# Attention kernel: query and key biases moved off TensorE, output product in three fp32r parts, two score products swapped in each slot

## The diff under test

The biases of queries and keys no longer enter as a two-row matmul ahead of each projection. ScalarE adds them when it copies the high part out of PSUM (one instruction for each half, as a bias has one value for each partition), and VectorE adds them in the subtraction for the low part. The router's bias is added by VectorE, which now also moves the router's logits out of PSUM in place of ScalarE. The output product, a plain float32 product before, is made of three fp32r products; its weights are split like the others, and VectorE makes a low part of the attention's output. In each slot the transposed scores of the present item come first, and the scores of the next item after them. The loads at the start follow: biases come as columns, and the eight copies that placed split biases are gone.

```diff
-        names = ["sq", "sk", "sv", "cq", "ck", "cv"]
-        biased = ["sq", "sk", "cq", "ck"]
+        names = ["sq", "sk", "sv", "so", "co", "cq", "ck", "cv"]
...
+        split_in = {-3: 2, -2: 3, -1: 4, 2: 5, 3: 6, 6: 7}
...
+            def load_bias(n):
+                for i in range(DC):
+                    eng.dma_start(qk_bias[n][:, i:i + 1], b_dram[n].rearrange("(g c d) -> c g d", c=DC, d=HD)[i],
+                                  allow_slow_non_contiguous=True).then_inc(ld_bias, 16)
...
-            eng.wait_ge(bias_split, 1)
-            for k in range(len(biased)):
-                for part, t in enumerate((bias_high, bias_low)):
-                    eng.dma_start(bias_rows[32 * k + part:32 * k + part + 1, :].bitcast(F32),
-                                  t[k:k + 1, :].bitcast(F32)).then_inc(bias_placed, 16)
...
             def high_part(it, q, bk, ready, high):
                 eng.wait_ge(ready, done(it))
+                if it == 0:
+                    eng.wait_ge(ld_bias, 16 * DC * len(qk_bias))
...
-                a.activation(proj_hi[q][:, :, :].rearrange("p c t -> p (c t)"), misc[bk][:, :], ACT.Copy).then_inc(high, 1)
+                bias = qk_bias[("c" if is_cross(it) else "s") + q]
+                for i in range(DC):
+                    last = a.activation(proj_hi[q][:, i, :], misc[bk][:, i * S:(i + 1) * S], ACT.Identity, bias=bias[:, i:i + 1])
+                last.then_inc(high, 1)
...
-                            a.activation(tables.lg[:, it * ST:(it + 1) * ST, :],
-                                         misc[0][:, S:S + ST * E].rearrange("p (t e) -> p t e", e=E), ACT.Copy).then_inc(act_lg, 1)
...
-                            a.activation(ot[:, :, :].rearrange("p c t -> p (c t)"), misc[0][:, :], ACT.Copy).then_inc(act_ot, 1)
+                            a.activation(ot_hi[:, :, :].rearrange("p c t -> p (c t)"), misc[0][:, :], ACT.Copy).then_inc(act_ot, 1)
...
-                v.tensor_tensor(proj_lo[q][:, :, :].rearrange("p c t -> p (c t)"), misc[bk][:, :],
-                                proj_hi[q][:, :, :].rearrange("p c t -> p (c t)").bitcast(F32), ALU.subtract).then_inc(ready, 1)
+                bias = qk_bias[("c" if is_cross(it) else "s") + q]
+                for i in range(DC):
+                    last = v.scalar_tensor_tensor(
+                        out=proj_lo[q][:, i, :], in0=misc[bk][:, i * S:(i + 1) * S], scalar=bias[:, i:i + 1],
+                        in1=proj_hi[q][:, i, :].bitcast(F32), op0=ALU.add, op1=ALU.subtract)
+                last.then_inc(ready, 1)
...
+                    if p == 1 and there(norm - 1) and is_cross(norm - 1):
+                        it = norm - 1 - B
+                        eng.wait_ge(pe_lg, it + 1)
+
+                        wait(eng, act_m, 2 * done(now))
+                        v.tensor_tensor(tables.lg[:, it * ST:(it + 1) * ST, :],
+                                        misc[0][:, S:S + ST * E].rearrange("p (t e) -> p t e", e=E),
+                                        rb_row[:, :].unsqueeze(1).to_broadcast([P, ST, E]), ALU.add).then_inc(dve_lg, 1)
...
+                    if p == 4 and there(fin):
+                        eng.wait_ge(act_ot, done(fin))
+                        v.tensor_tensor(ot_lo[:, :, :].rearrange("p c t -> p (c t)"), misc[0][:, :],
+                                        ot_hi[:, :, :].rearrange("p c t -> p (c t)").bitcast(F32), ALU.subtract).then_inc(dve_ot, 1)
...
-                at = 32 * biased.index(w + q)
-                pe.matmul(dst, bias_rows[at:at + 2, i * P:(i + 1) * P], one_rows[at:at + 2, :], start=True, stop=False)
                 last = split_product(
                     dst, lambda a: w_hi[w + q][:, a, i * P:(i + 1) * P], lambda a: w_lo[w + q][:, a, i * P:(i + 1) * P],
-                    lambda a: hi[:, a, :], lambda a: lo[:, a, :], first=False)
+                    lambda a: hi[:, a, :], lambda a: lo[:, a, :])
...
+                    if there(now):
+                        weights(now, p)
                     if there(smax):
                         if smax == 0 and p == 0:
                             eng.wait_ge(const_copied, 16 * 2 * len(left))
                         scores(smax, p)
-                    if there(now):
-                        weights(now, p)
...
                             for t in range(ST):
                                 dst = misc[0][:, S + t * E:S + (t + 1) * E]
-                                pe.matmul(dst, ones_row[0:1, 0:P], rb_sb[:, :], start=True, stop=False)
...
-                            wait(eng, act_ot, done(fin))
+                            wait(eng, dve_ot, done(fin))
                             wait(eng, act_m, 2 * done(now))
...
+                            eng.wait_ge(dve_ot, done(fin))
+                            n = "co" if is_cross(fin) else "so"
                             for t in range(ST):
-                                for i in range(DC):
-                                    last = pe.matmul(misc[2][:, t * D:(t + 1) * D], ot[:, i, t * P:(t + 1) * P], wo[:, i, :],
-                                                     start=(i == 0), stop=(i == DC - 1))
+                                last = split_product(
+                                    misc[2][:, t * D:(t + 1) * D],
+                                    lambda a: ot_hi[:, a, t * P:(t + 1) * P], lambda a: ot_lo[:, a, t * P:(t + 1) * P],
+                                    lambda a: w_hi[n][:, a, :], lambda a: w_lo[n][:, a, :])
```

More of the change, by code:

```diff
@@ L101, in attention_program @@
         bounce = nc.dram_tensor("qk_bounce", (2, 2, 2, HD, HC * DC * S), F32, kind="Internal").ap()
-        names = ["sq", "sk", "sv", "cq", "ck", "cv"]
-        biased = ["sq", "sk", "cq", "ck"]
+        names = ["sq", "sk", "sv", "so", "co", "cq", "ck", "cv"]
         w_hi = {n: sb(f"w_{n}_hi", [P, DC, D], F32R) for n in names}
         w_lo = {n: sb(f"w_{n}_lo", [P, DC, D], F32R) for n in names}
[L108 to L114, removed]
+        qk_bias = {n: sb(f"b_{n}", [P, DC]) for n in ("sq", "sk", "cq", "ck")}
         bv_col = {n: sb(f"bv_{n}", [P, DC]) for n in ("so", "co")}
@@ L118, in attention_program @@
         rw_sb = sb("rw_sb", [P, DC, E])
-        rb_sb = sb("rb_sb", [1, E])
+        rb_row = sb("rb_row", [P, E])
         ident = tables.ident
@@ L129, in attention_program @@
         c_in = two(sb, "c_in", [P, ST, D])
-        staged = [x_in[5], x_in[6], c_in[0], c_in[1], c_in[0], c_in[1]]
-        staging = [0, 1, 2, 3, 2, 3]
-        landing = [1, 1, 1, 1, 2, 2]
+        staged = [x_in[5], x_in[6], c_in[0], c_in[1], x_in[4], c_in[0], c_in[1], c_in[0]]
+        staging = [0, 1, 2, 3, 4, 2, 3, 2]
+        landing = [1, 1, 1, 1, 1, 2, 2, 3]
+        split_in = {-3: 2, -2: 3, -1: 4, 2: 5, 3: 6, 6: 7}
         xt_hi = sb("xt_hi", [P, DC, S], F32R)
@@ L152, in attention_program @@
         heads = sb("heads", [P, ST, D])
-        ot = sb("ot", [P, DC, S])
+        ot_hi = sb("ot_hi", [P, DC, S], F32R)
+        ot_lo = sb("ot_lo", [P, DC, S], F32R)
         y = two(sb, "y", [P, ST, D])
@@ L171, in attention_program @@
         misc = [bank("misc0"), bank("misc1"), bank("misc2")]
-        ld_w, w_split, w_halved = [sem(f"ld_w{k}") for k in range(4)], sem("w_split"), sem("w_halved")
-        ld_bias, ld_rows, ld_wo, const_made = sem("ld_bias"), sem("ld_rows"), sem("ld_wo"), sem("const_made")
+        ld_w, w_split, w_halved = [sem(f"ld_w{k}") for k in range(5)], sem("w_split"), sem("w_halved")
+        ld_bias, ld_rows, ld_bv, const_made = sem("ld_bias"), sem("ld_rows"), sem("ld_bv"), sem("const_made")
         ones_made, ones_placed, const_copied = sem("ones_made"), sem("ones_placed"), sem("const_copied")
-        one_rows_made, bias_halved, bias_split, bias_placed = (sem(n) for n in ("one_rows_made", "bias_halved", "bias_split", "bias_placed"))
         bv_spread, pe_bv, row_made = sem("bv_spread"), sem("pe_bv"), sem("row_made")
@@ L193, in attention_program @@
         dve_max, dve_joined, dve_inv = sem("dve_max"), sem("dve_joined"), sem("dve_inv")
-        dve_tr, dve_y = sem("dve_tr"), sem("dve_y")
+        dve_tr, dve_ot, dve_y = sem("dve_tr"), sem("dve_ot"), sem("dve_y")
         dve_stats, dve_mean = sem("dve_stats"), sem("dve_mean")
         pool_res, pool_eps, pool_rstd, pool_z = sem("pool_res"), sem("pool_eps"), sem("pool_rstd"), sem("pool_z")
-        pe_x2t, pe_lg, act_x2t, act_lg = sem("pe_x2t"), sem("pe_lg"), sem("act_x2t"), sem("act_lg")
+        pe_x2t, pe_lg, act_x2t, dve_lg = sem("pe_x2t"), sem("pe_lg"), sem("act_x2t"), sem("dve_lg")
         tables_chain = sem("tables_chain")
@@ L225, in load_x @@
                     eng.wait_ge(w_split, it - 4)
+                if it == 4:
+                    eng.wait_ge(w_split, 5)
+                    eng.wait_ge(pe_bv, 1)
                 if is_cross(it):
@@ L263, in _ @@
                 load_weight(k)
-            for k, n in enumerate(biased):
-                for i in range(DC):
```

(76 more changed lines are left out.)

## What the kernel has to compute

```python
Q = (q_in @ wq + bq).reshape(Bq, Sq, H, HD)
Kp = (k_in @ wk + bk).reshape(Bq, Sk, H, HD)
V = (v_in @ wv + bv).reshape(Bq, Sk, H, HD)
scores = jnp.einsum('bqhd,bkhd->bhqk', Q, Kp) / jnp.sqrt(jnp.float32(HD))
...
a = jax.nn.softmax(scores, axis=-1)
o = jnp.einsum('bhqk,bkhd->bqhd', a, V).reshape(Bq, Sq, Dm)
return o @ wo + bo
...
router_weights = jax.nn.softmax(xf @ rw + rb, axis=-1)
```

## Baseline

| what | value |
|---|---|
| median of 3 runs | 1428.33 us (1426.49 to 1432.58) |
| the profiled execution | 1442.61 us, its span 1440.8 us |
| TensorE (PE) busy, whole span | 1293.4 us, 90% |
| VectorE (DVE), ScalarE (ACT), GpSimd (POOL) busy | 912.9, 861.6, 573.7 us |
| 30 to 85 us: PE busy, granted clock | 38.37 of 55 us, 0.61 |
| 85 to 365 us (self-attention): PE, DVE, ACT busy, clock | 269.20, 160.02, 131.85 of 280 us, 0.98 |
| 410 to 690 us (cross-attention): PE, DVE, ACT busy, clock | 274.72, 168.27, 146.04 of 280 us, 0.91 |
| 100 to 740 us: ACT waits for the transposed scores on PE | 174.3 us (self) and 125.0 us (cross) |
| 100 to 740 us: DVE waits for the scores on PE | 111.6 us (self) and 110.2 us (cross) |
| 100 to 740 us: PE waits for the row maxima on DVE | 11.3 us and 5.7 us |
| one 128x512 subtraction on DVE (L582, at 520.67 us) | 0.69 us |
| one 128x512 copy on ACT (L464, at 520.04 us) | 0.59 us |

### Its profile

How to read it: one execution, slowest core, us unless ns; L and a number is a source line. 1 busy time by engine, 2 the same in 40 slices (tenths; PEclk the granted TensorE clock), 3 DMA queues, 4 the chain that set the end, 5 groups by cost and what they waited for, 6 DMA issues and landing times. The chain is left out here.

```text
span 1440.8 us, 33134 instructions
## 1 busy us (share of the span) xinstructions
PE 1293.4 (90%) x11719; PEld 1073.6 (75%) x11719; DVE 912.9 (63%) x1585; ACT 861.6 (60%) x1674; POOL 573.7 (40%) x802
## 2 busy tenths in 40 slices
PE   5689999999999999999999822999999999999955
PEld 4567777777776677777775522999999999999933
DVE  1245655556567655664666247788888888788635
ACT  1134444444545644554555402899999999899835
POOL 3003334243243324232242416255555555455348
PEclk9569999999999987997997855899999999999988
DMA  3776767768778665675753004876777777677355
GB/s 105 155 158 133 140 144 147 139 141 157 157 166 156 154 126 116 144 134 131 140 118 54 24 18 136 285 238 233 235 234 234 234 236 229 224 235 230 108 182 183
DMA packets 169528, 234.55 MB, mean 163 GB/s; under 512 B 19794, under 2 KB 129874, under 8 KB 169426
## 3 DMA queue, kind: packets, MB, share of 16 engines
q1 hardware_dynamic: 159378, 204.30, 56.5%
q0 software_dynamic: 10048, 28.85, 6.6%
HBM read 175.97 MB, written 56.39 MB: 161 GB/s over the span
## 5 line engine op out<-in xcount | busy, mean ns | idle before, releaser
L442 ACT ACTIVATE probs<-t_bank 128x768 f32<-128x768 f32 (+1 forms) x256 | 235.1, 918 | 348.7 <-PE t_bank L710 195.0
L549 DVE TENSOR_REDUCE maxima<-s_bank 128x4 f32<-128x1024 f32 x128 | 156.5, 1223 | 134.5 <-PE s_bank L673 134.5
L1409 DVE TENSOR_TENSOR wl<-w_raw,wh 128x512 fp32r<-128x512 f32 x312 | 215.3, 692 | 23.6 <-ACT wh L1375 2.9
L553 DVE TENSOR_REDUCE maxima<-s_bank 128x6 f32<-128x768 f32 x128 | 122.5, 957 | 143.5 <-PE s_bank L683 143.5
L1375 ACT ACTIVATE wh<-w_raw 128x512 fp32r<-128x512 f32 x312 | 198.6, 638 | 6.6 <-PEq L970 6.6
L1451 PE MATMUL h_bank<-xh,wh 128*128 128x256 f32 x624 | 180.6, 289 | 1.5 <-DVE xl L1413 1.5
L1451 PE MATMUL h_bank<-xl,wh 128*128 128x256 f32 x624 | 177.3, 284 | 0.0
L1451 PE MATMUL h_bank<-xh,wl 128*128 128x256 f32 x624 | 176.8, 283 | 0.0
L1433 PE MATMUL y_bank<-wh,hl 128*128 128x256 f32 x624 | 176.2, 282 | 0.0
L1433 PE MATMUL y_bank<-wh,hh 128*128 128x256 f32 x624 | 175.9, 282 | 0.2 <-DVE hl L1403 0.2
L1433 PE MATMUL y_bank<-wl,hh 128*128 128x256 f32 x624 | 175.6, 281 | 0.0
(11 more groups left out here) (263 smaller groups left out, 2991.9 us busy)
## 6 DMA issues: line engine op xcount, KB each, us to landing
w_raw<-in_L_xattn_e_w_dram SPq DMA_DIRECT2D x78, 1024.0 KB, 5.5
q_stack<-qk_bounce SPq DMA_DIRECT2D x64, 256.0 KB, 4.4
k_stack<-qk_bounce SPq DMA_DIRECT2D x64, 256.0 KB, 7.1
qk_bounce<-q_hi SPq DMA_DIRECT2D x32, 256.0 KB
qk_bounce<-q_lo SPq DMA_DIRECT2D x32, 256.0 KB
qk_bounce<-k_hi SPq DMA_DIRECT2D x32, 256.0 KB
qk_bounce<-k_lo SPq DMA_DIRECT2D x32, 256.0 KB
q_stack<-qk_bounce SPq DMA_DIRECT2D x64, 128.0 KB, 4.8
```

Of the source, the lines that this page charges most:

```text
L442: a.activation(probs[g % 2][:, 2 * (p % 2):2 * (p % 2) + 2].rearrange("p h a s -> p h (a s)")[:, :, 0:cols], t_bank[:, :].rearrange("p (h ...
L549: v.tensor_reduce(maxima[s][:, :, half, :, i].rearrange("p q c -> p c q"), s_bank[:, :].rearrange("p (c q k) -> p c q k", c=2, q=ST), axis ...
L553: v.tensor_reduce(maxima3[s][:, :, half, :, i].rearrange("p q c -> p c q"), s_bank[:, :].rearrange("p (c n) -> p c n", c=2)[:, :, 0:3 * P] ...
L1409: v.tensor_tensor(piece(wl[near.parity], j), piece(w_raw[near.parity], j), piece(wh[near.parity], j).bitcast(F32), ALU.subtract).then_inc( ...
```

## Measured

The edit saved 5.3% of the run time.

The changed kernel takes 1352.98 us (median of four runs, 1352.12 to 1353.45) against 1430.45 us for the kernel before in the same series: 0.947 of it, 95% interval 0.944 to 0.949, or 77.5 us less. The runs of the changed kernel lie within 1.3 us of each other; those of the kernel before are spread over 22 us (1426.49 to 1448.84). That difference in spread turned out to be a clue.

A forecast was written before the change was run, and what follows sets the result against it. TensorE was taken to bound the kernel, busy 274.72 of 280 us between 410 and 690 us. Removed work of 40, 10, 5 and 5 us sums to 60 us; with 6 us given back, 1428 - 60 + 6 = 1374 us, range 1348 to 1402 us.

The forecast's parts named there:

- Bias matmuls of queries and keys: Ahead of the projections: each matmul removed from TensorE saves 0.31 us; four for each of 32 items make 40 us.
- The router's bias: In the router: the bias pairs removed from TensorE cost 0.32 us each; two for each of 16 items make 10 us.
- The swap: Two score products in each slot: exponential starts earlier, maxima come later by some tenths; nothing counted for it.
- The output product: Output product to the scores behind it: 1.66 us instead of 1.83, 0.17 us for each item, 5 us in all.
- The start: First projection's 9.82 us wait for bias copies goes; perhaps 5 us reach the end, as queue issuing limits the rest.
- New waits: Value projection waits for the queries' low part, which comes later while TensorE arrives earlier; 6 us given back.
- The way to the other side: TensorE pauses more, its clock falls further; with low-part waits this gives 1438 us; slower by over 0.5%: 0.08.

## Review

### Why the prediction was right, and why the gain was larger

The prediction was 1374 us, 54 us less than before, in a range from 1348 to 1402 us. The measured 1352.98 us lies in the range, and the mechanism is the predicted one: TensorE set the pace, and what left its order came off the end. The gain is 77.5 us instead of 54.

The main cause is that TensorE has some 2 us less to do or to wait for in each of 32 items: at full clock a self-attention item went from 22.31 to 20.27 us, a cross-attention item from 23.8 to 21.65 us. The rest is the start of the kernel and the clock, which no longer falls between 410 and 690 us, in cross-attention.

Three steps between runs add up to the 77.5 us. Leaving only the router's bias matmuls out of the kernel before takes it from 1430.45 to 1404.29 us, 26 us, where the prediction had 10. The query and key biases, the output product and the start, less the new waits, take it on to 1366.24 us (the changed kernel with the old order of the two score products), 38 us, where the prediction had 40 + 5 + 5 - 6 = 44. The new order takes the last 13 us, where the prediction had nothing. So the terms that the prediction worked out one by one came a little smaller than it said, and the larger gain comes from the other two, which brought the time to within 5 us of the lower end of the range; that a rise of the clock was among them, no term foresaw. The runs are from different series, among which the median of the kernel before lay between 1430 and 1442 us, so the 26 us are the least certain; the other two steps show in the traces too, where the last item is stored at 803.90, 763.70 and 751.16 us. The terms, one by one:

- **Bias matmuls of queries and keys: 40 us predicted, about the right size.** They were priced at 0.31 us each, from one start to the next. With these matmuls alone left out, the self-attention item of the kernel before fell by 1.53 us and the shortest cross-attention item by 1.1 us (23.77 to 22.64), which over 16 items of each is 43 us; that kernel took 0.971 of the time before. The one between the query's and the key's projection cost more than the others: the step from one projection to the next is 0.11 us without it, and was 0.21 + 0.31 us with it, and the first step behind it 0.22 us instead of 0.13, some 0.5 us more in all.
- **The router's bias: 10 us predicted, and this is the step that failed.** It was priced by the time its two matmuls take, 0.32 us each, and nothing else. Left out alone from the kernel before, they are worth 32 us (1436.19 to 1404.29 us in the same series); put back alone into the changed kernel they cost 32 us (1352.98 to 1385.38 us). At full clock a cross-attention item of the kernel before fell from 23.78 to 23.06 us without them, which over 16 items is 11.5 us, about the price given; the rest is what the prediction left out: behind them TensorE's granted clock fell to half, and the items concerned took 24 to 29 us instead of 23.8. These falls were in the trace ahead of the prediction, as a clock of 0.91 in cross-attention against 0.98 in self-attention; I read the number as a state of the stage and did not look at what stood before each fall.
- **The swap: nothing predicted, 13 us measured in the changed kernel.** In each slot the scores of the next item came first before, and now come behind the transposed scores of the present item. With the old order put back the changed kernel took 1366.24 us. TensorE's wait for the row maxima in one self-attention item is 0.89 us with the old order and 0.34 us with the new. The prediction saw that the maxima come later by some tenths, but not that the scores which wait for them come later by as much and that the time of the transposed scores now covers VectorE's work of the slot before. The old order also makes the value projection wait longer for the queries' low part: 17.8 us between 100 and 690 us instead of 8.2. The kernel before has no such wait in that stretch; swapped alone in it, the order gained only 0.28 us an item in self-attention, and the time rose by a factor of 1.008, with the clock in cross-attention at 0.85 instead of 0.91. The value of the swap thus depends on the rest of the change, and effects measured alone in the kernel before do not add up to the total.
- **The output product: 5 us predicted, 7 us by the trace.** It takes 1.60 us instead of 1.83 us to the next product, 0.23 us for each of 32 items. It was not tried alone.
- **The start: 5 us predicted, its worth at the end not shown.** The first write of queries leaves 5.67 us earlier (31.67 to 26.00 us). The first finished item is stored 10.8 us earlier (137.55 to 126.77 us), but 7.5 us of that come also with the query and key bias matmuls alone left out and the loads as they were (130.09 us).
- **New waits: 6 us predicted, 8.2 us found.** The prediction expected the value projection to wait for the queries' low part, which comes later while TensorE arrives earlier. Between 100 and 690 us TensorE waits 8.2 us in 14 pieces for it; in the kernel before one such wait at the start is all that the trace shows. With the bias matmuls alone left out of the kernel before, the work of ScalarE and VectorE being the old one, it is already 5.1 us in 12 pieces, so the greater part goes with the earlier arrival of TensorE and not with the bias moved to those engines. The row of the waits of the changed kernel (waiting engine and line, releaser and line, total, times, longest):

```profile
PE misc L658 <- DVE q_lo L579: 8.2, 14, 0.6
```

The way to the other side that the prediction named, a clock that falls further since TensorE has less work, went the opposite way: the clock in cross-attention rose from 0.91 to 1.00.

What stays open: why two short matmuls bring the clock down. TensorE was recorded busy 3.00 of the 3 us ahead of the fall at 506 us; the nearest wait before it, 0.34 us at 502.7 us, is there as well in the kernel without the router's bias (0.33 us), where no fall follows. The router's other products, of 128 rows and 8 columns, stay in that kernel, so they alone do not bring the fall. Whether it is the single row of the bias matmuls, their eight columns, or only that they lengthen this piece of the order, was not tried; nor was why the falls are more and longer with the other order of the score products.

The Trainium skill says on its page "TensorE: Matmul & The Clock Gate", under "What's actually happening", that the clock is set by how busy the array has been lately. The recorded busy time does not bear this out for the falls seen here, with its 3.00 of the 3 us ahead of the one at 506 us, and no run shows activity by another measure. On the same page, under "HAM oscillation — how this bites in real kernels", the Trainium skill explains falls by waits for data. That does not cover these falls either, since the only wait near the one at 506 us is those 0.34 us, and it brings no fall where the router's bias is left out.

### What to carry to other kernels

A matmul with one or two rows can cost more than its own step. Here a two-row one between equal products cost some 0.5 us instead of 0.31, and two one-row ones took the clock down for the work behind them; so it is worth trying to add a bias on the engine that empties PSUM anyway, if that engine has room. When a stretch shows a clock below 1.00, look up each fall and what TensorE did just before it; an average can hide that one small group of instructions is the cause. Of two products in a slot that two other engines wait for, the order decides which of these engines gets time to catch up, and it is worth trying again after every change that moves the balance.

### What the runs showed of the hardware

Two matmuls of one row and eight columns for each item, 0.64 us of TensorE's time, cost 32 us of the whole: in the kernel that had them back, the granted clock went from 1.00 to 0.50 behind them in each of the ten cross-attention items between 460 and 690 us, while TensorE was busy 1.00 of each 1 us around the fall. A spread of 21 us between runs of one kernel (1426.65 us at a mean clock of 0.932, 1447.88 us at 0.917) shrank to 1.4 us once they were gone. A ScalarE copy of 128x512 took 0.59 us in one instruction, and 0.83 us as two of 128x256 with a bias for each partition.
